# Eight tiles of the shared expert moved ahead of the routed tiles in a mixture-of-experts block

**Profiler page.** The page is one execution under the profiler, slowest core; times in us unless marked ns, Lnnn a source line. Parts: engine busy times, 40 slices in busy tenths (PEclk is TensorE's granted clock), DMA queues, the critical chain, the costliest instruction groups (busy, mean ns, idle before and its releaser), DMA issues.

```text
span 1149.1 us, 31441 instructions
## 1 busy us (share of the span) xinstructions
PE 1039.7 (90%) x8681; PEld 916.4 (80%) x8682; DVE 839.0 (73%) x2269; ACT 602.4 (52%) x1442; POOL 588.4 (51%) x832
## 2 busy tenths in 40 slices
PE   3899999989999983799999999999999999999997
PEld 2567766766776752698899999999999999999996
DVE  4689898889989877355555555555555568888888
ACT  3888888878888852233333333333333333333332
POOL 3248878777887876455555555555555520000000
PEclk9999999999999995799999999999999999999999
DMA  2442322222223222222222222222222226555554
GB/s 78 126 132 76 94 72 72 83 79 72 75 82 85 64 62 60 58 69 68 68 65 68 64 69 66 66 69 67 65 69 67 65 65 187 166 166 162 168 165 126
DMA packets 144164, 102.84 MB, mean 89 GB/s; under 512 B 62226, under 2 KB 137300, under 8 KB 144084
## 3 DMA queue, kind: packets, MB, share of 16 engines
q1 hardware_dynamic: 126932, 69.56, 22.8%
q0 software_dynamic: 17152, 32.27, 9.1%
HBM read 62.11 MB, written 39.65 MB: 89 GB/s over the span
## 4 chain that ended last, share of the span: by engine, by line
PE 56%; issue 3%; DMA 1%; DVE 0%; POOL 0%; ACT 0%; SPq 0%; POOLq 0%; DVEq 0%
PE bank L1080 31%; PE bank L1248 15%; PE bank L1259 6%; PE bank L1226 4%; DMA y_rows<-vx,hot_rank 0%; DMA vx<-xn_rows,hot_rank 0%; DMA vx<-xn_rows 0%; POOL table L579 0%; DVE ol L904 0%; ACT oh L1059 0%; DVE vx L929 0%; DVE vx L944 0%; DVE vx L917 0%; DVE vx L939 0%; DVE xl L908 0%
## 5 line engine op out<-in xcount | busy, mean ns | idle before, releaser
L1059 ACT ACTIVATE oh<-bank 128x384 fp32r<-128x384 f32 x200 | 98.5, 492 | 320.0 <-PE bank L1259 320.0
L620 POOL DMA_INDIRECT y_rows<-vx,hot_rank x136 | 133.7, 983 | 169.4 <-DMA y_rows<-vx,hot_rank 108.3
L924 DVE TENSOR_TENSOR vx<-vx,bank 128x384 f32<-128x384 f32 x200 | 110.9, 554 | 138.7 <-ACT vx L1068 119.2
L977 ACT ACTIVATE vx<-vs,piece 128x384 f32<-128x384 f32 x352 | 188.0, 606 | 10.3 <-PE bank L1121 10.3
L1248 PE MATMUL bank<-wd,oh 128*128 (+1 forms) x600 | 175.7, 347 | 2.4 <-DVE ol L904 2.3
L1080 PE MATMUL bank<-wa_h,xh 128*128 (+1 forms) x400 | 153.5, 384 | 26.0 <-issue 26.0
L589 POOL TENSOR_SCALAR vx<-vs,piece 128x384 f32<-128x384 f32 x160 | 124.4, 790 | 63.7 <-PE bank L1121 48.4
L579 POOL DMA_INDIRECT table<-ids,place x128 | 127.2, 994 | 56.6 <-issue 32.2
L613 POOL DMA_INDIRECT vx<-xn_rows,hot_rank x133 | 128.0, 962 | 47.5 <-issue 38.7
L1068 ACT ACTIVATE vx<-bank 128x384 f32<-128x384 f32 x200 | 98.3, 492 | 99.6 <-PE bank L1080 99.6
L904 DVE TENSOR_TENSOR ol<-bank,oh 128x384 fp32r<-128x384 f32 x200 | 111.5, 558 | 42.8 <-ACT oh L1059 40.1
(11 more groups left out here) (192 smaller groups left out, 2272.9 us busy)
## 6 DMA issues: line engine op xcount, KB each, us to landing
vx<-y_rows SPq DMA_DIRECT2D x64, 192.0 KB, 2.6
vx<-xn_rows SPq DMA_DIRECT2D x64, 128.0 KB, 2.2
xin<-in_x_dram SPq DMA_DIRECT2D x32, 192.0 KB, 2.6
res_rows<-res SPq DMA_DIRECT2D x32, 192.0 KB, 2.7
xn_rows<-xn SPq DMA_DIRECT2D x32, 192.0 KB
xin<-res_rows SPq DMA_DIRECT2D x64, 96.0 KB, 2.0
out_dram<-vx SPq DMA_DIRECT2D x64, 96.0 KB, 1.7
hot_rank<-table SPq DMA_DIRECT2D x272, 0.5 KB, 1.6
```

The source lines that it names most:

```text
L620: pool.indirect_dma_start(y_rows, bass.IndirectOffsetOnAxis(ap=tile_dest[:, slot:slot + 1], axis=0), yo[:, slot, :], None).then_inc(y_put[ ...
L977: ins = act.activation(vx[:, :, i, :], vs[:, :, :], ACT.Copy, scale=piece[:, i:i + 1])
```

**Timings so far.**

| | before |
|---|---|
| time, median of 3 runs | 1151.81 us (1149.83 to 1153.41) |
| time of the profiled execution | 1150.96 us |
| span of its trace | 1149.1 us |
| TensorE busy | 1039.7 us (90%) |
| VectorE busy | 839.0 us (73%) |
| ScalarE busy | 602.4 us (52%) |
| GpSimd busy | 588.4 us (51%) |
| granted TensorE clock, mean | 0.978 |

**Reference program.**

```python
# x: [32, 16, 16, 192] float32, so 8192 tokens of 192 channels
x = x + conv_attention(layernorm(x))          # q, k = relu(.) + eps; per head kv = k^T v, mixed over 16 pieces; q kv; w_out, b_out
t = tokens(x)                                 # 8192 x 192
xf = layernorm(t)
shared_out = (silu(xf @ Wg_s) * (xf @ Wu_s)) @ Wd_s          # 192 -> 384 -> 192
logits = xf @ W_router + expert_bias                          # 8 experts
top_vals, top_idx = top_k(logits, 2); rw = softmax(top_vals)
routed_out = sum over the two experts e of rw_e * (silu(xf @ Wg_r[e]) * (xf @ Wu_r[e])) @ Wd_r[e]
out = t + shared_out + routed_out
```

**Patch.** Tiles 0 to 7 are now the first eight tiles of the shared expert, tiles 8 to 143 the routed ones, and tiles 144 to 199 the other 56 shared ones. SyncE loads the rows of the early tiles straight from the stored rows; it waits for the scatters and the plan at step 4. VectorE does the first part of the plan before the tile stage and the rest in three parts in steps 0 to 2, and the routing weights in step 8; the plan's scratch lies in `kvbd`. An early tile's result is added to the residual on VectorE and stored back to `res_rows`. When all routed rows are stored, GpSimd loads these rows and the two routed rows of each token, scales and adds them with four operations a tile, and stores to the output. The low parts 2 and 3 of each expert's weights are split on VectorE one step later, behind the moments, and no longer behind the residual. The loops of the tile stage begin eight steps later.

```diff
+EARLY = 8
+LATE = EARLY + ROUTED_TILES
...
-        past = flat[0:1, 0:RT * E].rearrange("p (e t) -> p e t", e=E)
-        tile_sum, tile_s, iota_t = (flat[0:1, (E + n) * RT:(E + n + 1) * RT] for n in range(3))
-        tile_sum_i = flat[0:1, (E + 3) * RT:(E + 4) * RT].bitcast(I32)
-        tile_e = flat[0:1, (E + 4) * RT:(E + 5) * RT]
+        scratch = kvbd[0:1, :, :, :].rearrange("p h i c -> p (h i c)")
+        past = scratch[:, 0:RT * E].rearrange("p (e t) -> p e t", e=E)
+        tile_sum, tile_s, iota_t = (scratch[:, (E + n) * RT:(E + n + 1) * RT] for n in range(3))
+        tile_sum_i = scratch[:, (E + 3) * RT:(E + 4) * RT].bitcast(I32)
+        tile_e = scratch[:, (E + 4) * RT:(E + 5) * RT]
+        early_rows = raw[:, :].rearrange("p (n c) -> p n c", n=4)
...
-        B_STEPS = (0, 8, RT - 4, RT + 8, ALL_TILES - 4, ALL_TILES + 5)
+        B_STEPS = (0, EARLY + 8, LATE - 4, LATE + 8, ALL_TILES - 4, ALL_TILES + 5)
 
         def batches(s, k):
 
@@ -322,10 +327,18 @@
         def b_steps(eng, step):
 
             first, loop1, end1, loop2, end2, end = B_STEPS
-            run_steps(eng, lambda s: step(s, lambda k: s.number() is None or s.number() + k < RT),
+            run_steps(eng, lambda s: step(s, lambda k: s.number() is None or EARLY <= s.number() + k < LATE),
                       first, loop1, end1, loop2)
-            run_steps(eng, lambda s: step(s, lambda k: s.number() is not None and s.number() + k < RT),
+            run_steps(eng, lambda s: step(s, lambda k: s.number() is not None and s.number() + k < LATE),
                       loop2, loop2, end2, end)
+
+        def is_early(s, k):
+
+            return s.number() is not None and 0 <= s.number() + k < EARLY
+
+        def own_tile(s, k):
+
+            return k if is_early(s, k) else k - RT
...
-            for s in scattered:
-                sp.wait_ge(s, 16 * 2 * J * BATCH // 2)
+            sp.wait_ge(xn2_out, 32 * BATCH)
             sp.wait_ge(res_out, 16 * BATCH)
-            sp.wait_ge(xn2_out, 32 * BATCH)
-            sp.wait_ge(plan_ok, 1)
 
             def first_row(t):
                 return sp.value_load(tile_row[0:1, bass.ds(t, 1)], min_val=0, max_val=TABLE - P)
@@ -494,33 +504,45 @@
                 return y_rows[0:2 * TOKENS, :].rearrange("(n t) c -> t n c", n=2)[bass.ds(s.linear(U // J * TOK, b * TOK), TOK)].rearrange(
                     "(p j) n c -> j p n c", j=J)[j]
 
-            for t in range(4):
-                load_tile_ids(t, t)
+            for t in range(3):
+                sp.dma_start(xg[:, t, :], shared_rows(xn2_rows, Step(sp, 0, 0), t)).then_inc(xs_in[t], 16)
 
             def step_b(s, routed):
-                slot = s.slot(0, 4)
-                if tiles(s, 4) and routed(4):
-                    reach(sp, xg_in[slot], s.dma(0, 4))
-                    load_tile_ids(s.n(4), slot)
                 if tiles(s, 3) and not routed(3):
                     slot = s.slot(3, 4)
                     reach(sp, b_xt_ps, s.n(3 - 4 + 1))
                     sp.dma_start(xg[:, slot, :], shared_rows(xn2_rows, s, 3)).then_inc(xs_in[slot], 16)
                 if tiles(s, -2) and not routed(-2):
                     slot = s.slot(-2, 4)
-                    reach(sp, b_both, s.n(-2 - 4 - RT + 1))
+                    if is_early(s, -2):
+                        reach(sp, b_early, s.n(-2 - 4 + 1))
+                    else:
+                        reach(sp, b_both, s.n(-2 - 4 - LATE + 1))
                     sp.dma_start(resg[:, slot, :], shared_rows(res_rows, s, -2)).then_inc(resg_in[slot], 16)
-                    if s.number() == RT + 2:
+                    if s.number() == LATE + 2:
                         for y in y_put:
                             sp.wait_ge(y, 16 * RT // 4)
-                    sp.dma_start(yg[:, slot, :, :], routed_rows(s, -2)).then_inc(yg_in[slot], 16)
+                    if not is_early(s, -2):
+                        sp.dma_start(yg[:, slot, :, :], routed_rows(s, -2)).then_inc(yg_in[slot], 16)
+                if is_early(s, -3):
+                    slot = s.slot(-3, 4)
+                    reach(sp, b_early, s.n(-3 + 1))
+                    sp.dma_start(shared_rows(res_rows, s, -3), yo[:, slot, :]).then_inc(y_out[slot], 16)
+                if tiles(s, 4) and routed(4):
+                    if s.number() == EARLY - 4:
+                        for done in scattered:
+                            sp.wait_ge(done, 16 * 2 * J * BATCH // 2)
+                        sp.wait_ge(plan_ok, 1)
+                    slot = s.slot(0, 4)
+                    reach(sp, xg_in[slot], s.dma(0 - EARLY, 4))
+                    load_tile_ids(s.n(4 - EARLY), slot)
                 if tiles(s, -2) and routed(-2):
                     slot = s.slot(-2, 4)
-                    reach(sp, y_put[slot], s.dma(-2 - 4, 4))
-                    load_tile_dest(s.n(-2), slot)
-                if tiles(s, -5) and not routed(-5):
+                    reach(sp, y_put[slot], s.dma(-2 - 4 - EARLY, 4))
+                    load_tile_dest(s.n(-2 - EARLY), slot)
+                if tiles(s, -5) and not routed(-5) and not is_early(s, -5):
...
                 if s.number() == BATCH + 1:
-                    pool.wait_ge(mix_ok[1], BATCH)
+                    pool.wait_ge(orow_ok, BATCH)
...
-            for t in range(3):
-                slot = t
-                pool.wait_ge(tile_ids_in[slot], 16)
-                if t == 0:
-                    pool.wait_ge(mix_ok[1], BATCH)
-                pool.indirect_dma_start(xg[:, slot, :], None, xn2_rows,
-                                        bass.IndirectOffsetOnAxis(ap=tile_ids[:, slot:slot + 1], axis=0)).then_inc(xg_in[slot], 16)
             b_steps(pool, step_b)
+
+            for y in y_put:
+                pool.wait_ge(y, 16 * RT // 4)
+            for y in y_out:
+                pool.wait_ge(y, 16 * EARLY // 4)
+            pool.wait_ge(weights_ok, 1)
+            for t in range(EARLY):
+                if t:
+                    pool.wait_ge(early_out, 16 * t)
+                b, j = divmod(t, J)
+                rows = slice(b * TOK, (b + 1) * TOK)
+                pool.dma_start(early_rows[:, 0, :], res_rows[rows, :].rearrange("(p j) c -> j p c", j=J)[j]).then_inc(early_in, 16)
+                for n in range(2):
+                    pool.dma_start(early_rows[:, 1 + n, :], y_rows[n * TOKENS + b * TOK:n * TOKENS + (b + 1) * TOK, :].rearrange(
+                        "(p j) c -> j p c", j=J)[j]).then_inc(early_in, 16)
+                pool.wait_ge(early_in, 48 * (t + 1))
+                for n in range(2):
+                    pool.tensor_scalar(early_rows[:, 1 + n, :], early_rows[:, 1 + n, :], mix[:, n, t:t + 1], 1.0, ALU.mult, ALU.mult).then_inc(early_done, 1)
+                    pool.wait_ge(early_done, 4 * t + 2 * n + 1)
+                    pool.tensor_tensor(early_rows[:, 3 * n, :], early_rows[:, 0, :], early_rows[:, 1 + n, :], ALU.add).then_inc(early_done, 1)
+                    pool.wait_ge(early_done, 4 * t + 2 * n + 2)
+                pool.dma_start(out_rows[rows, :].rearrange("(p j) c -> j p c", j=J)[j], early_rows[:, 3, :]).then_inc(early_out, 16)
+            pool.wait_ge(early_out, 16 * EARLY)
...
-                    if stage is residual and parts(s, 0) and s.slot(0, U) >= 2:
-
-                        split_low(dve, dve_passed, s, 0)
+                    if stage is moments and parts(s, -1) and s.slot(-1, U) >= 2:
+
+                        split_low(dve, dve_passed, s, -1)
...
+            ends_of = ends[:, 2, :]
+
+            def plan_needs():
+
+                dve.wait_ge(total_ok, 1)
+                dve.wait_ge(iota_ok, 1)
+                chain(dve.tensor_scalar(cnt_i, proj_ps[:, 0:E], float(P - 1), None, ALU.add))
+                chain(dve.tensor_scalar(need_i, cnt_i, P.bit_length() - 1, None, ALU.arith_shift_right))
+                chain(dve.tensor_copy(need, need_i))
+                sums = need[0:1, :]
+                for n, span in enumerate((1, 2, 4)):
+                    dve.tensor_copy(ends[:, n, 0:span], sums[:, 0:span]).then_inc(plan, 1)
+                    step[0] += 1
+                    chain(dve.tensor_tensor(ends[:, n, span:E], sums[:, span:E], sums[:, 0:E - span], ALU.add))
+                    sums = ends[:, n, :]
+                chain(dve.tensor_scalar(need_e[:, :], need[0:1, :], 256.0, None, ALU.add))
+
+            def plan_passed():
+
+                for e in range(E):
+                    dve.tensor_scalar(past[:, e, :], iota_t, ends_of[:, e:e + 1], need_e[:, e:e + 1], ALU.is_ge, ALU.mult).then_inc(plan, 1)
+                step[0] += E
+
+            def plan_tiles():
+
+                dve.wait_ge(plan, step[0])
+                chain(dve.tensor_reduce(tile_sum[:, :], past.rearrange("p e t -> p t e"), AX.X, ALU.add))
+                chain(dve.tensor_copy(tile_sum_i[:, :], tile_sum[:, :]))
+                chain(dve.tensor_scalar(tile_sum_i[:, :], tile_sum_i[:, :], 8, None, ALU.arith_shift_right))
+
```

(94 more changed lines are left out.)

**Forecast.** The prediction took TensorE to bound the tile stage and to be nearly full in the attention stage. It summed 1151.8 - 19.8 (hand-over) + 2 (given back) - 2 (attention stage) to about 1132 us, range 1125 to 1140.

**Effect.** The edit saved 2.3% of the run time.

| | before | after |
|---|---|---|
| time, median | 1152.61 us (1149.83 to 1154.10, 4 runs) | 1126.45 us (1121.49 to 1128.78, 4 runs) |
| ratio, 95% interval | | 0.9768 (0.9738 to 0.9797) |
| profiled execution | 1150.96 us | 1128.78 us |
| span of its trace | 1149.1 us | 1126.9 us |

The change makes the kernel 2.3% faster, about 26 us.

The account below looks back on a forecast made before the run.

Parts of the forecast that it names:

- the hand-over: From attention to the expert tiles: the first transpose starts at about 446.7 instead of 466.5, closing a 19.8 us gap.
- 2 us from the attention stage: Attention stage: the subtraction of 1.25 us moves to where VectorE idles for ScalarE, credited with 2 us.
- 2 us given back: Tile stage: 1 us for VectorE's plan between the first tiles, 1 us for collisions with GpSimd's late work.
- The one for GpSimd's additions: Late tiles: GpSimd's tail runs while VectorE is 89% busy, so 1 us is allowed for collisions.
- The one for the start: Start of the tile stage: VectorE runs its plan between the first tiles, 1 us taken back.
- The slack: First routed tile: eight shared tiles last until about 472, while the gather lands near 466.
- The idle time of 1.23 us: Attention stage: VectorE idles 1.23 us for ScalarE at the place the subtraction moves to.
- The rival: Attention stage: weight buffer freed later, each of 32 steps waits 1 us longer, about 1164 us; slower 0.04.

**Why the prediction was right, and which of its steps were off.**

The forecast was 1132 us, within 1125 to 1140, as the sum of 19.8 us from the hand-over, 2 us from the attention stage and 2 us given back. The kernel takes 1126.45 us. The hand-over came as forecast; the attention stage brought 6.9 us in place of 2, which is nearly all of the 5.5 us by which the forecast was too high.

**The main cause.** TensorE no longer idles between the stages while the table of scattered token numbers is completed and read. Its first transpose followed the last matmul of the attention stage by 20.56 us before and follows it by 0.55 us now; that is 20.0 us, where 19.8 were forecast. With this part alone, the subtraction of the weights put back to its old place, the kernel took 0.9829 of the time before, 19.6 us less. When the early tiles were made to wait for the scatters as well, TensorE idled 16.1 us again and 15 us (about 4 either way) of the gain were gone.

**What was given back.** It was forecast that TensorE sets the tile stage and that 200 tiles stay 200 tiles. From the first transpose to the end the traces show 682.6 us before and 682.5 us after, and 681.7 us in the old tile stage with only the subtraction moved. So under 1 us is given back in sum, where two allowances of 1 us each were made. The one for GpSimd's additions did not show: TensorE starts 6.6 matmuls a microsecond with GpSimd at work beside it and without, though its additions took 0.60 us each, over the 0.3 to 0.5 us that were forecast. The one for the start, where VectorE works out the plan between the first tiles, has about the right size: the first three tiles took 8.77 us in place of 7.70. But TensorE waited hardly longer for VectorE there (1.26 us once, 1.09 before); it ran at the lower clock for longer, 7.6 us from its first transpose in place of 4.9, and why stays open. A wait of 1.07 us for the rows of one late tile, in the trace of before alone, hides this in the sum.

**The slack was smaller than the forecast said.** It put the first gather's landing at 466 and its use at 472, 6 us apart. The gather is issued at 464.36 and lands 2.9 us later, at about 467.3, and the first routed tile is transposed at 469.01, so 1.7 us are left. SyncE is why: it stores an early tile first (460.33) and asks for the table's numbers 1.66 us later (461.99). That store waits for VectorE's addition of the residual, at 459.94. In the kernel before SyncE asked 2.25 us after the last scatter had been issued, which would be about 459.0 here, and with four early tiles, where no store stands ahead, it asked after 2.2 us. Eight tiles just suffice: with one less, 3.2 us earlier, TensorE would wait about 1.5 us by these numbers (an estimate). With four, TensorE idled 8.4 us ahead of the first routed tile and the kernel took about 9 us more.

**The step that was mis-sized.** In the attention stage the subtraction for the low parts of the expert weights was moved on VectorE. This was credited with 2 us, since TensorE showed nearly full there. Alone it is worth 6.9 us (4.3 to 9.5), measured on the kernel before with that one edit. The chain is this: in one step of four the subtraction of 1.25 us stood on VectorE between the addition of the residual and its statistics; ScalarE, in strict order, waited 0.85 us for them; its scaling of v came later by that, and TensorE waited up to 0.7 us for it. With the subtraction behind the statistics that step takes 12.3 us in place of 13.1. Five such steps between 100 and 400 us make 3.7 us, and the whole stage ends 5.2 to 7.1 us sooner in traces without a stray step; the first and last steps of the stage, which were not taken apart, hold most of the rest. The forecast looked at VectorE's idle time, in which the subtraction would fit, and took TensorE's busy share for the limit of the stage. The idle time of 1.23 us that it named stands in another step than the subtraction; in a step with the subtraction, at 154.87, it is 0.91 us. It should have looked at the step whose ScalarE waited for VectorE: the price of the old place stood there in the trace.

**The rival.** It was feared that the weight buffer, freed later, would hold ScalarE by 1 us in each attention step. It does hold it, but little: between 60 and 412 us ScalarE waits 3.3 us in all, in six steps, for the load of the down weights, where it did not wait for it before. In the step from 149.03 to 161.36 it waits 0.6 us, and that step is still the shorter one by 0.8 us.

**The profile and the median.** The profiled execution shows 2.2 us from the attention stage and not 6.9. For about 6 us the granted clock was 0.50 of full speed, and that step took 14.9 us in place of 12.0, which is 2.9 us. Stray steps come in some traces and not in others: the step of 14.9 us in front of this one is in three of the six traces of this case. A single trace of a change of 0.5% can hide half of it; the lengths of the other steps show the gain all the same.

**What to carry to other kernels.**

Where a stage has to wait for a table or a plan, look for work that needs neither and put as much of it ahead as the wait lasts, counted to the landing of the first gather; the end of the kernel is the place to take it from when the limiting engine has the same total either way. Where several engines feed each other in turn, as in the attention stage here with TensorE busy for 284 of 300 us, a busy share near 100% on one does not price a move on another: find the step of the pattern that is longer than its neighbours, and the wait in it that they lack. Leftover additions go well to an engine that is idle beside the late work, if they end long before the kernel does.

**What the runs showed of the hardware.**

Operations that read SBUF on VectorE and GpSimd at the same time held each other up. While VectorE ran the subtraction for the weights' low part in its old place (1.25 us, in the new place 0.96), GpSimd's addition for the counts of the same step took 0.92 us, and it takes 0.22 us with the subtraction out of the way. In its new place the subtraction meets a later operation of GpSimd, which has one input and takes 1.03 us in place of 0.26:

```profile
150.11 1.25 DVE L374 TENSOR_TENSOR wb<-raw,wb 64x768 fp32r<-64x768 f32 x1
150.52 0.92 POOL L385 TENSOR_TENSOR taken<-hot 128x16 f32<-128x16 f32 x1
...
152.59 0.26 POOL L572 TENSOR_SCALAR ids<-ids 128x8 int32<-128x8 int32 x1
```

```profile
150.01 0.22 POOL L398 TENSOR_TENSOR taken<-hot 128x16 f32<-128x16 f32 x1
...
151.33 0.96 DVE L387 TENSOR_TENSOR wb<-raw,wb 64x768 fp32r<-64x768 f32 x1
...
151.37 1.03 POOL L594 TENSOR_SCALAR ids<-ids 128x8 int32<-128x8 int32 x1
```

So the move did not free GpSimd of the meeting; it freed VectorE of 0.3 us.

The Trainium skill's page "SBUF — State Buffer", section "Who interferes with whom", says that a VectorE instruction with two SBUF inputs contends with a GpSimd instruction that reads SBUF, and these rows agree. In the late tiles the same pairing cost little: VectorE's addition of two SBUF operands took 365 ns on average with GpSimd at work and 349 ns without.

In the profiled execution of after, the granted clock fell from 1.00 to 0.50 (2.4 to 1.2 GHz) behind a wait of 2.68 us of TensorE, and matmuls of 384 columns took 0.52 us in place of 0.34. In the kernel with the early tiles made to wait for the scatters a wait of 2.71 us at the same place brought it down too, and in the kernel before one of 2.63 us left the clock at 1.00:

```profile
237.75 0.66 PE L1140 MATMUL bank<-qa_h,xh 128*128 128x384 f32 x1 [2.68 <-DVE ks L757]
```

```profile
241.00 0.42 PE L1080 MATMUL bank<-qa_h,xh 128*128 128x384 f32 x1 [2.63 <-DVE ks L719]
```

The Trainium skill's page "TensorE: Matmul & The Clock Gate", section "What's actually happening", has the clock at just these two levels, lower when idle. Why two of these waits brought it down and the third did not stays open, as does what made VectorE's subtraction for xl, once in each of these three executions, take 3.41, 3.46 and 3.48 us in place of 0.68; the other three traces do not have it.
